# Attention seams: scores of step 0 split around the weighing, one copy and one maximum moved

## What was changed

Each engine's list is changed at the seam. TensorE: the turned scores of step 0 come first, without padding ahead of them; then the weighing of the batch before, which now also waits for the first placed copy; then the plain scores of step 0. ScalarE: exponential 0 stands between the two placed copies instead of behind them. VectorE: maximum 7 comes ahead of the statistics of `combine`. In the last batch, which has no next one, the padding is left out and the weighing keeps its place.

```diff
--- before.py
+++ after.py
@@ -984,9 +984,6 @@
 
 
                 q = 1 - p
-                if v == 0:
-                    pe.wait_ge(exp_done, STEPS * b + v + 1)
-                    keep_busy(EXP_BANK, 3)
                 if scores_next:
                     scores_free(b + 1, v)
                 if b == 0 and v == 1:
@@ -1001,6 +998,19 @@
                 if scores_next:
                     scores_part(q, v, 1, 2 * (v % MAX_BUF)).then_inc(s_filled, 1)
 
+            def turned_step(b, p):
+
+                pe.wait_ge(qs_ready, 2 * b + 1)
+                pe.wait_ge(exp_done, STEPS * b + 1)
+                scores_t_part(p, 0, 0)
+                scores_t_part(p, 0, 1).then_inc(t_filled, 1)
+
+            def scores_step(b, q):
+
+                scores_free(b, 0)
+                scores_part(q, 0, 0, 0)
+                scores_part(q, 0, 1, 0).then_inc(s_filled, 1)
+
             def place_shifted(b, p, pair, bank=M0):
 
                 pe.wait_ge(max_done, SU * b + 4 * pair + 4 + MAX_BUF)
@@ -1055,11 +1065,15 @@
 
                 q, last = 1 - p, not place_next
                 if b:
-                    step(b, p, 0, place_next)
+                    turned_step(b, p)
                 if last:
                     pe.wait_ge(v_ready, BATCH)
+                elif b:
+                    pe.wait_ge(qk4_ready, 4 * b + 5)
                 if tail:
                     weigh(b - 1, q, 1)
+                if b and place_next:
+                    scores_step(b + 1, q)
                 if place_next:
                     place(b + 1, q, 2, M0)
                 step(b, p, 1, place_next)
@@ -1393,6 +1407,8 @@
             def batch(b, p, tail=True, place_next=True, project_next=True):
                 q = 1 - p
                 exps(b, 0)
+                if b and place_next:
+                    copy_placed(b + 1, q, 1, M0)
                 if tail:
                     copy_weighed(b - 1, 1)
                 if place_next:
@@ -1430,7 +1446,6 @@
                     act.activation(act_pad[:, :], neg_half[:, 0:1], ACT.Gelu)
                 if project_next:
                     copy_placed(b + 2, p, 0, M1)
-                    copy_placed(b + 2, p, 1, M0)
 
             def split_sel(half):
                 act.wait_ge(att_loaded, 32)
@@ -1974,11 +1989,10 @@
                 if b >= 2:
                     gating(FIRST_UNIT + b - 2)
                     add_chosen(FIRST_UNIT + b - 2)
-                if norm:
-                    combine(b + 3, apply_part=False)
                 if place_next:
                     maxima(b + 1, 7)
                 if norm:
+                    combine(b + 3, apply_part=False)
                     combine(b + 3, sum_part=False)
                     vec.wait_ge(x_done, b + 4)
                     a_norm(b + 3, apply_part=False)
```

## What the kernel has to compute

```python
x = x + 0.5 * ffn(layernorm(x))   # 8 experts of 128-512-128 with gelu, top 2, then a layernorm
x = x + attention(layernorm(x))   # 16 heads of 8, rotary positions, softmax over 256 keys
x = x + 0.5 * ffn(layernorm(x))   # the same weights

def attention(x):
    q, k, v = x @ w_q.T, x @ w_k.T, x @ w_v.T      # heads of 8
    q, k = rope(q), rope(k)
    att = softmax(einsum('bqhd,bkhd->bhqk', q, k) / sqrt(8))
    return einsum('bhqk,bkhd->bqhd', att, v).reshape(b, s, 128) @ w_o.T
```

## Baseline

| | us |
|---|---|
| median of 3 runs | 445.15 (443.82 to 447.6) |
| profiled execution, its time | 441.24 |
| profiled execution, its span | 439.4 |
| PE busy | 380.3 (87%) |
| VectorE (DVE) busy | 327.3 (74%) |
| ScalarE (ACT) busy | 259.4 (59%) |
| GpSimd (POOL) busy | 228.6 (52%) |

### Profiler output for the unedited kernel

How to read it: one execution, slowest core, us unless ns; L and a number is a source line. 1 busy time by engine, 2 the same in 40 slices (tenths; PEclk the granted TensorE clock), 3 DMA queues, 4 the chain that set the end, 5 groups by cost and what they waited for, 6 DMA issues and landing times.

```text
span 439.4 us, 10056 instructions
## 1 busy us (share of the span) xinstructions
PE 380.3 (87%) x3076; PEld 305.1 (69%) x3076; DVE 327.3 (74%) x1078; ACT 259.4 (59%) x525; POOL 228.6 (52%) x293
## 2 busy tenths in 40 slices
PE   4776899997999998888898898989899799999920
PEld 3453689996898865666665666666588699998820
DVE  4779566555876788888989998785567955568995
ACT  2346458665556565768576757674776466675600
POOL 4478776878654353323243634334146768445551
PEclk9788899999999999999999999979999999999985
DMA  9912822223122019960000000000202222252321
GB/s 263 336 56 71 247 74 59 61 61 91 49 55 78 20 35 335 318 201 25 2 26 14 20 8 24 14 14 32 56 26 61 67 62 61 60 147 62 115 75 58
DMA packets 33202, 37.79 MB, mean 86 GB/s; under 512 B 5504, under 2 KB 28032, under 8 KB 32752
## 3 DMA queue, kind: packets, MB, share of 16 engines
q1 hardware_dynamic: 28144, 27.36, 21.3%
q0 software_dynamic: 4544, 9.35, 6.3%
q10 hardware_dynamic: 464, 0.45, 0.5%
HBM read 26.71 MB, written 20.36 MB: 107 GB/s over the span
## 4 chain that ended last, share of the span: by engine, by line
PE 66%; DVE 11%; ACT 7%; POOL 6%; issue 6%; DMA 2%; POOLq 0%; SPq 0%; ACTq 0%; DVEq 0%
PE ps L1028 7%; PE ps L833 7%; PE ps L819 6%; PE ps L806 5%; PE ps L834 4%; PE ps L807 4%; PE ps L808 4%; PE ps L939 4%; PE ps L676 3%; PE ps L838 2%; PE ps L919 2%; PE ps L894 2%; ACT stage L1381 2%; DVE ring_lo L1909 2%; PE ps L1037 2%
## 5 line engine op out<-in xcount | busy, mean ns | idle before, releaser
L1325 ACT ACTIVATE stage<-ps 128x512 f32<-128x512 f32 x78 | 46.7, 598 | 67.8 <-PE ps L808 67.7
L1909 DVE TENSOR_REDUCE ring_lo<-ps 128x4 fp32r<-128x1024 f32 x64 | 77.8, 1218 | 11.8 <-PE ps L928 11.2
L1381 ACT ACTIVATE stage<-ps 128x1024 f32<-128x1024 f32 x64 | 65.5, 1023 | 19.6 <-PE ps L939 18.8
L833 PE MATMUL ps<-w_hl,bg_hi 128*128 x234 | 64.4, 344 | 1.7 <-DVE stage L1810 1.7
L1802 DVE TENSOR_TENSOR ring_hi<-ps,bg_hi 128x512 fp32r<-128x512 f32 x78 | 53.8, 690 | 16.0 <-ACT bg_hi L1332 15.8
L834 PE MATMUL ps<-w_hl,ring_hi 128*128 x312 | 60.6, 235 | 0.0
L509 POOL DMA_INDIRECT sorted_x<-rows,place_at x32 | 32.0, 999 | 48.4 <-DVE place_at L1617 42.4
L1796 DVE TENSOR_TENSOR bx<-ps,bx 128x128 fp32r<-128x128 f32 x78 | 22.5, 288 | 46.2 <-ACT bx L1307 39.2
L543 POOL DMA_INDIRECT expert_y<-stage x39 | 38.4, 985 | 35.3 <-DVE stage L1810 31.9
L543 POOL DMA_INDIRECT expert_y<-stage,arena x39 | 38.8, 994 | 33.0 <-DVE stage L1810 28.6
L834 PEld LDWEIGHTS ps<-w_hl,ring_hi 128*128 128x128 f32 x312 | 53.9, 191 | 0.0
(11 more groups left out here) (192 smaller groups left out, 934.6 us busy)
## 6 DMA issues: line engine op xcount, KB each, us to landing
sorted_x<-fill SPq DMA_DIRECT2D x8, 1096.5 KB, 17.1
stage<-w SPq DMA_DIRECT2D x16, 256.0 KB, 6.7
stage<-sorted_x SPq DMA_DIRECT2D x39, 64.5 KB, 1.9
arena<-sorted_x SPq DMA_DIRECT2D x39, 64.5 KB, 1.9
y_got<-expert_y SPq DMA_DIRECT2D x16, 128.0 KB, 2.3
stage<-expert_y SPq DMA_DIRECT2D x16, 128.0 KB, 2.4
x_tok<-x SPq DMA_DIRECT2D x4, 256.0 KB, 5.2
sorted_x<-rows,place_at POOLq DMA_INDIRECT x64, 2.3
```

Source lines behind the costliest of these rows:

```text
L833: pe.matmul(both, bg_hi[:, s, c, :], w, start=(c == 0), stop=False, skip_group_check=True)
L1325: act.activation(g_full[:, s, :], ps[:, H_BANK, :], ACT.Gelu).then_inc(g_done, 1)
L1381: act.activation(prob[:, 2 * v:2 * v + 2, :], ps[:, at:at + 2, :], ACT.Exp, scale=SCALE)\
L1909: vec.tensor_reduce(shift_v[:, t, :, 24].rearrange("p (r g j) -> p r j g", r=2, g=2)[:, pair, 2 * jp:2 * jp + 2, :], ps[:, at:at + 2, :].r ...
```

## Measured

New time over old: 1.017, so slower.

The changed kernel takes 452.55 us (median of 10 runs, 448.37 to 457.53) against 444.27 us (440.96 to 447.6); the ratio is 1.017, with a 95% interval of 1.0119 to 1.022. It is slower, by 8.3 us between the medians. (The ratio leaves out three runs near 457 us, over 1.5% above the fastest, so it is a little smaller than that of the medians.) The profiled execution of after took 451.11 us, its span is 449.2 us.

A forecast was written before the change was run, and what follows sets the result against it. Each period was bound by waits through TensorE and ScalarE to the copy of y, then VectorE to the cosine product. Gains of 0.5 twice, 0.1 and 0.9 against 3 x 0.3 lost gave 1.1 us gained: 444.3 us, range 440.5 to 448.5.

The forecast's parts named there:

- The gain on TensorE and ScalarE: At the seams between attention batches: turned scores start near 238.6 instead of 239.61 us, weighing near 239.05 instead of 240.12.
- step 1: After each seam on TensorE: this step of the next batch should start some 0.5 us earlier.
- the padding that goes there: Seam into the last batch, where nothing is copied: only the padding goes, a gain of 0.9 us.
- what VectorE's gap costs: VectorE at the seam: about 1.1 us idle after maximum 7 moves, making batches 3, 4 and 5 each about 0.3 us longer.
- only gap: VectorE ahead of the ranks: its single idle time in a period, 0.79 us, set against the new 1.1 us idle time.
- the way to the other side: TensorE's granted clock: one or two more 0.50 stretches, 2 us each, about 448 us; slower by over 1%: chance 0.18.

## Afterwards

### Why the prediction was wrong

The forecast was 444.3 us, no measurable change, with a range from 440.5 to 448.5. Measured were 452.55 us against 444.27.

**The main cause** is the move of maximum 7 ahead of the statistics, not the reorder of the scores and copies. With that maximum alone put back, the changed kernel takes 441.29 us, 11.3 us less. The move costs in two ways. VectorE idles 1.14 us at the seams into batches 1 to 5, waiting for GpSimd's work on the statistics, and that delays what TensorE waits for. And in the changed kernel, which has no padding, the granted clock of TensorE falls from 1.00 to 0.50, that is from 2.4 to 1.2 GHz, once in every batch from batch 1 to 6, where the kernel before has one such stretch, in batch 6.

In the profiled executions the first way takes 5.6 us over batches 1 to 5 and the second 8.2 us over batches 0 to 5. Together that is more than the 11.3 us between the medians, because the execution profiled with the maximum put back is the fastest of its ten (436.57 us).

**The gain on TensorE and ScalarE was rightly forecast, a little too small.** The prediction had step 1 start 0.5 us earlier; exponential 1 comes 5.31 us after exponential 7 instead of 5.94, so 0.63. With the maximum put back, at full clock, batches 3 to 5 take 20.46 us instead of 20.88, and batch 0 takes 19.57 us instead of 20.69: 0.4 us gained in the middle and 1.1 us at the start, where 0.5 was counted. Into the last batch, 0.9 us was forecast for the padding that goes there: exponential 0 follows exponential 7 after 1.71 us instead of 2.53, so 0.8.

**The step that failed: what VectorE's gap costs.** The idle time was put at 1.1 us and is 1.14, so the gap itself was seen. The next step failed, that VectorE's "only gap" of 0.79 us ahead of the ranks would take most of it up, leaving 0.3 us in batches 3, 4 and 5. The delay meets the chain before that gap: TensorE's placing of group 3 waits for VectorE's first division, which before ended only 0.5 us ahead of it (245.16 and 245.67). That wait delays exponential 3 and with it the copy of y that opens the ranks, so that the gap ahead of the ranks moves along instead of closing: it was still 0.57 us with the maximum moved alone. Moved alone, the maximum makes a batch at full clock 21.59 us long instead of 20.88, so 0.7 us and not 0.3. It also costs 0.3 us in batch 1, for which no loss was counted, and 0.65 us in batch 2, for which at most 0.4 was. On the shorter seam the same end of 21.58 us stands against 20.46, so 1.1 us: VectorE sets the pace, and all that the reorder gained is lost with it. Over batches 1 to 5 at full clock that is 0.93 + 1.31 + 1.11 + 1.12 + 1.13 = 5.6 us. When, in the kernel before with the maximum moved, the first division was put ahead of maximum 1, batches 1 and 2 came back to 20.12 and 20.36 us, and later ones at full clock to 21.3 us.

**The clock was named only as the way to the other side, at a chance of 0.18, and it was the largest term.** The prediction allowed "one or two more" stretches at 2 us each, about 448 us. Before's own stretch was read as 293 to 297 us, and is 291.9 to 298.8. The price was right for stretches as long as that: batches 2 to 5 lose 2 us each to one of 6.8 us. The number was not: there are six instead of one, so five more (the one in batch 1 is of 3.4 us and costs 0.3 us). With three padding matmuls placed into TensorE's wait of 1.03 us, and nothing else changed, the clock stays at 1.00 from 178 to 295 us, and the kernel takes 446.34 us, 6.2 less. With the padding back at the seam it takes 446.94 us, 5.6 less. But the padding isn't the cause by itself: taken out of the kernel before and nothing else, it leaves the clock up and the time at 442.1 us, a ratio of 0.9967 (0.9919 to 1.0016). The moved maximum alone, with the padding kept, costs more than that: 448.57 us, with two low stretches instead of one in the fastest of its four executions, and more low clock in two of the others (0.935 and 0.934 over the execution against its 0.949). Of the kernels run, only the changed one, with both and with the reorder of the scores, has a fall in each of batches 1 to 6. Both without the reorder were not run, so whether the reorder has a part in it is not shown.

From 178 to 310 us, where the changed kernel has its six falls, TensorE makes no pause of more than 1.04 us. In the batch that begins at 221.58 us TensorE stood idle for 0.28, 1.03 and 0.34 us, ending at 226.76, 228.89 and 230.40, and the clock fell between 230 and 231:

```profile
226.00:228.00 2.00, 1.58 (x17) 1.06 (x15) 2.00 (x4) 1.50 (x3) 0.99 (x3) 1.00 0.23 66
228.00:230.00 2.00, 1.11 (x12) 0.84 (x12) 1.97 (x5) 0.67 (x2) 1.75 (x3) 1.00 0.03 8
230.00:232.00 2.00, 1.66 (x13) 1.60 (x10) 1.55 (x3) 1.82 (x4) 0.00 (x0) 0.66 0.00 0
232.00:234.00 2.00, 1.99 (x15) 1.39 (x14) 0.93 (x5) 1.48 (x4) 0.00 (x0) 0.50 0.00 0
```

(stretches of after; columns: PE, PEld, DVE, ACT, POOL busy, granted clock, DMA share, GB/s). PE was busy for 1.11 of the 2 us that ended at 230, the wait and its surroundings. That share alone does not bring the fall: in the kernel before with only the padding taken out, TensorE waits 1.07 us at a seam and is busy for 0.93 of the 2 us around it, and the clock stays at 1.00.

The Trainium skill, TensorE: Matmul & The Clock Gate, section "A second HAM failure mode: psum-queue depth-cycling", describes another kernel, of bf16 matmuls that cycle through PSUM banks, in which TensorE "micro-idles between MM groups frequently enough that HAM oscillates" (HAM is its name for what gates the clock). The trace agrees as far as it goes: with only such short pauses, the clock here goes down and up again once per batch.

What stays open is why the clock holds without the padding when the maximum stays in place. Total busy time doesn't tell the two apart: from 178 to 290 us the kernel without padding alone has PE busy for 95.05 us at a clock of 1.00, the changed kernel for 102.10 us at 0.86 (its matmuls being slower). The length of a single wait doesn't either, as said. That the wait at the placing is what tips it fits four runs: it is 1.0 us in the changed kernel, 0.3 us with either padding and gone with the maximum put back. It is not the whole account: batch 6 has a fall without such a wait, here and in the kernel before. No run took away that wait alone with the padding out.

### What to carry to other kernels

An operation that seems to stand in an engine's way may be what hides another engine's latency: before moving it, look at what the next operation waits for, and charge the full gap to the chain unless slack is shown at the first place where the chain meets that engine, not at its largest idle time. Where batches repeat, count a clock risk once per batch: here the low stretches came with each batch, at 2 us for each long one. The length of a wait did not tell which kernel would have them: 1.03 us came with falls in one kernel and 1.07 us without them in another. Matmuls whose result nobody reads can be put where TensorE waits anyway: there they took nothing from the chain and gave back 6.2 us. At the seam the same three gave back 5.6 us, which is not told apart from it (the ratios to the kernel before are 1.0057, 1.0011 to 1.0103, and 1.0113, 1.0071 to 1.0155). Neither makes up for the moved maximum; leaving it in place does, at 441.29 us.

### What was not expected of the hardware

Less padding did not lower the clock by itself (442.1 us, clock 1.00 from 178 to 290 us), though three full matmuls went from each seam and TensorE then waited 1.06 to 1.08 us there. In the changed kernel, which lacks the same padding, has the maximum moved and waits 1.01 to 1.04 us elsewhere, there is a fall in each batch but the first and the last.

A fall costs by its length: with one of 6.8 us batches 2 to 5 take 23.0, 23.7, 23.5 and 23.5 us, and 21.0, 21.6, 21.6 and 21.6 us without, so 2 us each. One of 3.4 us costs 0.3 us in batch 1 (20.76 against 20.43), and 0.7 us in batch 3 of the kernel with the maximum moved alone (22.29 against 21.59).
